# A mixture-of-experts stage: equal strips in a tile, earlier routing, nine row buffers, plain partner gathers

## What was changed

A tile of 128 slots now holds four strips of 32, one of each expert of the unit; before it held 96 slots of one expert and 32 of the fourth. ReLU's output is then one regular pattern, written by one instruction. The routing of groups 2 and 3 goes ahead of group 0's normalisation on VectorE, and on TensorE between the up-projections that run ahead (group 3's matrix products stay behind unit 0). There are nine units' buffers instead of eight: three units run ahead and three beside; the last buffer row lies where the squares were written, and these go elsewhere. The last group's partners are gathered into the four buffers and added by VectorE, and all of them go ahead of the result rows of group 2. VectorE's work on the outputs of groups 1 and 2 is placed later within the last group.

```diff
-NR = 8
+NR = 9
...
-          "h18 h19 h20 h21 y16 y17 h22 y18 y19 h23 y20 y21 y22 y23 y24 y25 y26 y27 y28 y29 y30 y31").split()
+          "h18 h19 h20 h21 h22 h23 y16 y17 y18 y19 y20 y21 y22 y23 y24 y25 y26 y27 y28 y29 y30 y31").split()
...
     pe.wait_ge(R["map_read"], h + 1)
     for j in range(TPB):
-        last = nc.tensor.matmul(bank[ROWS:P, j * 3 * NB:(j + 1) * 3 * NB], R["ident"][0:ROWS, 32 * j:32 * j + 32],
-                                W.MAP[:, :, :, EB - 1], start=True, stop=True)
+        for g in range(EB):
+            last = nc.tensor.matmul(bank[32 * g:32 * g + 32, j * 3 * NB:(j + 1) * 3 * NB],
+                                    R["ident"][0:ROWS, 32 * j:32 * j + 32], W.MAP[:, :, :, g], start=True, stop=True)
...
-        ring = [HS[:, t, :] for t in range(NT)] + [spare[:, t * FF:(t + 1) * FF] for t in range(NR * TPB - NT)]
+        ring = [HS[:, t, :] for t in range(NT)] + [spare[:, t * FF:(t + 1) * FF] for t in range(NR * TPB - NT - 1)]
+        ring.append(R["SO"][:].rearrange("p t d -> p (t d)"))
...
                 if h == GR - 1:
-                    sp.wait_ge(add_done, (GR - 2) * NT)
+                    sp.wait_ge(add_done, (GR - 1) * NT)
...
             results(12, 16)
-            partners_added(18, 22)
-            results(16, 18)
-            partners_added(22, 23)
-            results(18, 20)
-            partners_added(23, 24)
+            partners(18, 24)
+            results(16, 20)
             results(20, 24)
...
-                    experts = [n % NB * EB + (j if q < 3 else EB - 1) for q in range(4)]
+                    experts = range(n % NB * EB, (n % NB + 1) * EB)
...
+            def routes(h):
+                pe.wait_ge(R["hot_done"], 2 * (h + 1))
+                if h == GR - 1:
+                    pe.wait_ge(R["rows_done"], h)
+                map_products(nc, R, W, pM, h, range(2 * GT))
+                last_products(nc, pe, R, W, pM, h)
...
             for m in range(NU):
-                for n in ahead_of(m):
+                for n in ahead_of(m)[0:1]:
                     up(n)
-                if m % NB == 0:
-                    for c in range(FC):
-                        h_transposes(m, c)
                 if m == 0:
                     pe.wait_ge(R["pf_done"], 2)
                     for h in (2, 3):
                         for i in range(GT):
                             position_products(nc, R, W, pY[h - 2], h, i)
+                for n in ahead_of(m)[1:]:
+                    up(n)
+                if m == 0:
+                    routes(2)
+                if m % NB == 0:
+                    for c in range(FC):
+                        h_transposes(m, c)
...
-                if m < 2:
-                    pe.wait_ge(R["hot_done"], 2 * (m + 3))
-                    if m:
-                        pe.wait_ge(R["rows_done"], GR - 1)
-                    map_products(nc, R, W, pM, m + 2, range(2 * GT))
-                    last_products(nc, pe, R, W, pM, m + 2)
+                if m == 0:
+                    routes(3)
...
-                    src = pN[k % 2][:, 0:TPB * P].rearrange("p (j s) -> p j s", j=TPB)
-                    for cols, slots in ((slice(0, TPB * ROWS), slice(0, ROWS)), (slice(TPB * ROWS, EB * ROWS), slice(ROWS, P))):
-                        r = nc.scalar.activation(HT[c][:, cols].rearrange("p (j s) -> p j s", j=TPB), src[:, :, slots],
-                                                 ACT.Relu, bias=lnh[:, 1, h, c:c + 1], scale=lnh[:, 0, h, c:c + 1])
-                    r.then_inc(ht_done, 1)
+                    src = pN[k % 2][:, 0:TPB * P].rearrange("p (j g s) -> p j g s", j=TPB, g=EB)
+                    nc.scalar.activation(HT[c][:].rearrange("p (g j s) -> p j g s", g=EB, j=TPB), src,
+                                         ACT.Relu, bias=lnh[:, 1, h, c:c + 1], scale=lnh[:, 0, h, c:c + 1]
+                                         ).then_inc(ht_done, 1)
...
             def added(m):
-                if m // NB == GR - 1:
-                    return
...
-            normed(0)
             choice.prefixes()
             choice.positions(2, pY[0])
             choice.positions(3, pY[1])
             choice.gates()
-            normed(1)
             choice.values()
-            normed(2)
             choice.spread(2)
-            result(0)
             choice.map_rows(2, pM)
             choice.last_rows(2, pM)
+            normed(0)
             choice.spread(3)
+            normed(1)
+            normed(2)
+            result(0)
+            choice.map_rows(3, pM)
+            choice.last_rows(3, pM)
...
```

More of the change, by code:

```diff
@@ L1236, in gates @@
         c.mark(nc.vector.tensor_tensor(W.g[:, :, 1], W.zs, self.EX[:, :, NE], ALU.mult))
-        c.run(nc.vector.tensor_scalar(W.base, self.quarter, 32.0, None, ALU.mult))
+        c.run(nc.vector.tensor_scalar(W.base, self.quarter, -64.0, None, ALU.mult))
         c.mark(nc.vector.scalar_tensor_tensor(W.base, self.eidx, float(ROWS), W.base, ALU.mult, ALU.add))
@@ L1246, in values @@
         c.mark(nc.vector.tensor_tensor(W.g, W.g, W.valid, ALU.mult))
-        c.mark(nc.vector.tensor_scalar(W.row, W.sl, 63.5, 1.0, ALU.is_lt, ALU.add))
-        c.mark(nc.vector.tensor_scalar(W.low, W.sl, 31.5, None, ALU.is_lt))
+        c.mark(nc.vector.tensor_scalar(W.row, W.sl, 63.5, None, ALU.is_gt))
+        c.mark(nc.vector.tensor_scalar(W.low, W.sl, 31.5, None, ALU.is_gt))
         c.run(nc.vector.tensor_tensor(W.base, W.base, W.sl, ALU.add))
@@ L1251, in values @@
         c.run(nc.vector.tensor_tensor(W.row, W.row, W.low, ALU.add))
-        c.mark(nc.vector.tensor_scalar(W.gs, W.gs, 1e-9, None, ALU.max))
-        c.run(nc.vector.scalar_tensor_tensor(W.row, self.quarter, 2.5, W.row, ALU.is_gt, ALU.mult))
+        c.run(nc.vector.tensor_scalar(W.gs, W.gs, 1e-9, None, ALU.max))
         c.mark(nc.vector.reciprocal(W.gs, W.gs))
-        c.mark(nc.vector.scalar_tensor_tensor(W.row, W.row, -float(ROWS), W.base, ALU.mult, ALU.add))
+        c.mark(nc.vector.scalar_tensor_tensor(W.row, W.row, float(ROWS), W.base, ALU.mult, ALU.add))
         self.v.wait_ge(self.R["tok_done"], 2 * self.pair + 2)
@@ L1284, in map_rows @@
         self.v.wait_ge(R["map_read"], h + 1)
-        nc.vector.tensor_copy(R["IDX"][0:ROWS, h, :, :].rearrange("p q (e j) -> p q e j", j=TPB), MAP[:, 0:2, :, 0:TPB])
-        nc.vector.tensor_copy(R["G128"][0:ROWS, h, :].rearrange("p (e j) -> p e j", j=TPB), MAP[:, 2, :, 0:TPB])
         nc.vector.tensor_copy(R["G96"][0:ROWS, h, :], MAP[:, 2, :, :].rearrange("p e r -> p (e r)"))
@@ L1290, in last_rows @@
         nc, R = self.nc, self.R
-        extra = bank[ROWS:P, 0:TPB * 3 * NB].rearrange("p (j q e) -> p q e j", j=TPB, q=3)
+        slots = bank[:, 0:TPB * 3 * NB].rearrange("p (j q e) -> p q e j", j=TPB, q=3)
         self.v.wait_ge(R["last_mm"], h + 1)
-        nc.vector.tensor_copy(R["G128"][ROWS:P, h, :].rearrange("p (e j) -> p e j", j=TPB), extra[:, 2, :, :])
-        nc.vector.tensor_copy(R["IDX"][ROWS:P, h, :, :].rearrange("p q (e j) -> p q e j", j=TPB),
-                              extra[:, 0:2, :, :]).then_inc(R["rows_done"], 1)
+        nc.vector.tensor_copy(R["G128"][:, h, :].rearrange("p (e j) -> p e j", j=TPB), slots[:, 2, :, :])
+        nc.vector.tensor_copy(R["IDX"][:, h, :, :].rearrange("p q (e j) -> p q e j", j=TPB),
+                              slots[:, 0:2, :, :]).then_inc(R["rows_done"], 1)
 def position_products(nc, R, W, bank, h, i):
@@ L1809, in expert_layers @@
         W = Routes(space, 1)
-        squares = R["SO"][:].rearrange("p t d -> p (t d)")
+        squares = R["O"][:].rearrange("p t d -> p (t d)")
         free = R["EX"].rearrange("p h b r e -> p (h b r e)")[:, 0:2 * GT * (NE + 1)]
@@ L1879, in _ @@
                 h, j = m // NB, m % NB
-                if h >= 2 and 1 <= j <= 2:
-                    x_load(h - 1, j - 1)
+                if (h, j) in ((2, 1), (2, 2), (3, 1), (3, 4)):
+                    x_load(h - 1, int(j > 1))
                 for n in ahead_of(m):
@@ L1892, in _ @@
                     x_load(0, 1)
-                if h >= 2 and j < 2:
-                    x_store(h - 2, j)
+                if (h, j) in ((2, 0), (2, 1), (3, 0), (3, 3)):
+                    x_store(h - 2, int(j > 0))
             x_load(3, 0)
@@ L2098, in square @@
             def square(t):
-                if t // NT in (0, GR - 1):
+                if t < NT:
                     landed(act, R, place("h", t // NT, t % NT))
@@ L2147, in _ @@
                     std(m)
-                for n in ahead_of(m)[1:2]:
+                for n in ahead_of(m)[1:]:
                     hidden(n)
@@ L2250, in _ @@
             choice.gates()
-            normed(1)
             choice.values()
-            normed(2)
             choice.spread(2)
-            result(0)
             choice.map_rows(2, pM)
             choice.last_rows(2, pM)
+            normed(0)
             choice.spread(3)
+            normed(1)
[3 more added lines that the diff above has]
```

(43 more changed lines are left out.)

## The program it belongs to

```python
def per_group(xf, lw, lb):                       # 4 groups of 1024 tokens
    combine, dispatch = top2_dispatch(xf, Wg, C) # two experts a token, C = 86 slots an expert
    h = moe_apply(xf, combine, dispatch, W1, b1) # 128 -> 512; sums a token's two expert rows
    h = layer_norm(h, lw, lb)
    h = jax.nn.relu(h)
    return moe_apply(h, combine, dispatch, W2, b2)  # 512 -> 128, the same routes
...
out = jax.vmap(per_group)(xg, ln_hid_w, ln_hid_b)
...
return layer_norm(out + x, ln_out_w, ln_out_b)
```

## Where the time went without the edit

| what | value |
|---|---|
| median of 3 runs (lowest, highest) | 1134.74 us (1133.13, 1136.36) |
| profiled execution, time / span | 1132.77 us / 1131.0 us |
| TensorE busy in the span | 900.0 us (80%) |
| ScalarE busy | 783.8 us (69%) |
| VectorE busy | 593.1 us (52%) |
| GpSimd busy | 358.1 us (32%) |
| mean granted TensorE clock, share of full | 0.906 |

### Profiler output for the unedited kernel

The page is one execution under the profiler, slowest core; times in us unless marked ns, Lnnn a source line. Parts: engine busy times, 40 slices in busy tenths (PEclk is TensorE's granted clock), DMA queues, the critical chain, the costliest instruction groups (busy, mean ns, idle before and its releaser), DMA issues. The chain is left out here.

```text
span 1131.0 us, 19204 instructions
## 1 busy us (share of the span) xinstructions
PE 900.0 (80%) x6570; PEld 420.9 (37%) x6570; DVE 593.1 (52%) x2000; ACT 783.8 (69%) x1188; POOL 358.1 (32%) x332
## 2 busy tenths in 40 slices
PE   3856984764899999999989999998769888596750
PEld 2653663332112222222222223232257556365650
DVE  7389856896102444444455245333253237686557
ACT  1234341436999999999989999996566665675540
POOL 5312532555300000000000000213576577765743
PEclk9677986887899999999999999999979989998885
DMA  5000000247344311121211112245876655677841
GB/s 167 1 1 0 1 1 0 70 124 188 98 153 129 91 43 52 34 58 43 61 43 38 53 38 63 58 129 167 241 135 155 219 165 165 187 234 142 161 118 53
DMA packets 93691, 109.68 MB, mean 97 GB/s; under 512 B 12125, under 2 KB 66014, under 8 KB 93482
## 3 DMA queue, kind: packets, MB, share of 16 engines
q1 hardware_dynamic: 78932, 78.80, 23.2%
q0 software_dynamic: 12416, 27.80, 11.8%
q10 hardware_dynamic: 2262, 2.06, 0.6%
HBM read 68.90 MB, written 39.71 MB: 96 GB/s over the span
## 5 line engine op out<-in xcount | busy, mean ns | idle before, releaser
L1519 ACT ACTIVATE s_e<-s_ps 128x1024 f32<-128x1024 f32 x512 | 476.7, 1066 | 14.0 <-PE s_ps L1689 13.3
L1702 PE MATMUL s_acc<-s_e,s_v 128*32 128x512 f32 x2048 | 275.4, 610 | 0.7 <-ACT s_e L1519 0.7
L1135 POOL DMA_INDIRECT x_in<-x_tokens,rows_of x72 | 71.8, 998 | 461.2 <-DVE rows_of L1294 426.1
L1689 PE MATMUL s_ps<-qk 51*128 51x512 bf16 x1024 | 181.0, 389 | 23.2 <-ACT s_e L1519 9.5
L1689 PEld LDWEIGHTS s_ps<-qk 51*128 51x128 bf16 x1024 | 41.2, 93 | 273.9 <-ACT s_e L1519 255.9
L2128 ACT ACTIVATE qk<-e_pn,ln_hid 128x288 f32<-128x288 f32 x192 | 85.8, 506 | 31.2 <-PE e_pn L2024 31.2
L2040 PE MATMUL e_py<-w,qk 128*96 128x128 f32 x768 | 105.1, 285 | 0.0
L2040 PEld LDWEIGHTS e_py<-w,qk 128*96 128x96 f32 x768 | 94.6, 173 | 0.0
L2010 PE MATMUL e_ph<-w,qk 128*32 128x512 f32 x576 | 77.5, 610 | 8.5 <-ACT e_hs L2095 4.7
L2024 PE MATMUL e_pn<-ident,e_hs 128*128 128x128 f32 x216 | 41.4, 311 | 47.3 <-DVE e_hs L2184 24.0
L1135 POOL DMA_INDIRECT e_ya<-y_rows,take x64 | 65.0, 1016 | 35.0 <-issue 27.5
(11 more groups left out here) (429 smaller groups left out, 1432.2 us busy)
## 6 DMA issues: line engine op xcount, KB each, us to landing
h_rows<-e_hs SPq DMA_DIRECT2D x54, 256.0 KB, 3.6
w<-in_w SPq DMA_DIRECT2D x10, 768.0 KB, 5.8
qk<-parts_q SPq DMA_DIRECT2D x60, 96.0 KB
qk<-parts_k SPq DMA_DIRECT2D x60, 96.0 KB
h_rows<-x_res SPq DMA_DIRECT2D x18, 256.0 KB, 2.9
qk<-parts_k SPq DMA_DIRECT2D x60, 64.0 KB
parts_q<-b_parts SPq DMA_DIRECT2D x16, 192.0 KB, 2.7
parts_k<-b_parts SPq DMA_DIRECT2D x16, 192.0 KB, 2.7
```

What stands on the lines that cost most here:

```text
L1135: nc.gpsimd.indirect_dma_start(dst, None, rows, bass.IndirectOffsetOnAxis(ap=idx, axis=0), compute_op=op).then_inc(R["landed"][k % FLIGHT] ...
L1519: nc.scalar.activation(E[g % 4][:, 2 * pair:2 * pair + 2, :], pS[BUFFER["score", 2 * g + pair]][:].rearrange("p (a s) -> p a s", a=2), ACT ...
L1689: last = nc.tensor.matmul(pS[BUFFER["score", 2 * g + pair]][:, a * CH:(a + 1) * CH], K[c % 2][rows, pair, j * P:(j + 1) * P], Q[c % 2][row ...
L1702: last = nc.tensor.matmul(acc[hu % 2][32 * h:32 * h + 32, :], V4[c % 2][:, j, h, :], E[g % 4][:, h, :], start=j == 0, stop=j == TB - 1)
```

## On the chip

Faster: a run takes 1.5% less time than it did.

With the change the kernel takes 1116.67 us (median of four runs, 1114.52 to 1118.94), the kernel before 1133.93 us in the runs beside them. The ratio is 0.9849, with a 95% interval of 0.9822 to 0.9876: 17 us faster, 14 to 20 by the interval. The profiled execution took 1115.23 us, its span is 1113.4 us and the mean granted clock of TensorE 0.907. Forecast was 1100 us with a range of 1086 to 1120: the right side, inside the range, and half of the expected gain.

What follows compares the result with a forecast made beforehand. GpSimd, issuing every indirect gather, was taken as the engine that hardly rests. Waits of 8.8 and 14.5 plus 11.1 us give 34.4, less about 2 (routing), plus 2 (ReLU): 34 us, 1134.7 to about 1100; 8 in 10 between 1086 and 1120.

Steps and rivals of the forecast that it cites:

- The wait of 8.8 us for group 1's stored rows vanishes: GpSimd's standstill for the last stored hidden row of group 1, 8.8 us, should vanish nearly whole, as that row comes earlier.
- The wait of 14.5 us for group 3's stored rows vanishes nearly whole: GpSimd's standstill for the last stored hidden row of group 3, 14.5 us, should vanish nearly whole through nine row buffers.
- The plain gathers save 11.1 us on GpSimd: Last group's 18 partner gathers become plain, 1.01 instead of 1.63 us each: 11.1 us less of GpSimd.
- VectorE's 18 additions, 12.4 us, lie mostly beside other work: VectorE adds the last group's partners, 0.69 us each, 12.4 us, most beside other work, though four gather buffers wait on them.
- The routing fits the idle stretch and costs 2 us at its end: Routing put first fills VectorE's 19.9 us wait for group 0's first deviations and costs perhaps 2 us at its end.
- The wide ReLU brings 2 us: One ReLU replaces 0.59 and 0.43 us on ScalarE, shortening TensorE's waits but not GpSimd's queue; counted as 2 us.
- The tail after the last stored result stays: The stretch after the last stored result was claimed to stay as it was.
- The strongest way to a slower end: Late routing delays group 0's first products some 20 us; buffers behind VectorE leave about 11 us of gain: some 1144 us.

## Looking back

### Why the prediction was right in its side and twice too large

The main cause of the 17 us: the stored rows that GpSimd waits for come earlier. By one profiled execution of each kernel, counted from the first partner gather of group 0 (the copy of the other expert's row for each slot), group 1's first partner gather came 8.5 us earlier and group 3's 13.3 us earlier. The last group, where cheaper gathers should have brought 11 us more, became only 2.5 us shorter, because GpSimd and TensorE wait there for VectorE's queue.

Which part of the change brings how much was measured by adding the parts one after the other to the kernel with the strips and VectorE's new order alone (1133.4 us, no gain by itself). By the medians the plain gathers of the last group brought 5.3 us, the wide ReLU 5.2, the ninth buffer 2.8 and the routing put first 3.5. In the trace the ninth buffer brought the first partner gather of group 1 forward by 6.6 us, and the stretch of the last group became 3.7 us longer again. Taken away one at a time from the full change, the four parts cost about 8 us together by the medians, but 18 by the ratios to the kernel before in the same rounds; each single difference is uncertain by some 4 us. So the two pairs are clear of noise (gathers and ReLU together 9 to 10 us, ninth buffer and routing 6 to 8), the share of a single part is not, and whether the parts stand in for each other is not shown.

With the outputs of group 1's second half left unnormalised on VectorE (about 12 us of its work in the last group) the full change took 1107.6 instead of 1116.7 us. So VectorE's queue holds the last group. What the same omission would gain in the kernel before, where VectorE is less busy in that stretch, was not run.

- **The wait of 8.8 us for group 1's stored rows vanishes: right.** It measured 0.8 us. From group 0's first partner gather to group 1's the trace has 63.6 instead of 72.0 us.
- **The wait of 14.5 us for group 3's stored rows vanishes nearly whole: the first step that failed.** It is still 6.9 us. I added up the waits of one queue, 8.8 and 14.5 us. But when GpSimd gets through its queue earlier, it only stands longer before the same row; what counts is how much earlier that row is stored. Group 3's first partner gather came 13.3 us earlier, counted from group 0's first, where the sum had 23.3 us.
- **The plain gathers save 11.1 us on GpSimd: the second step that failed.** The saving is there (1.03 instead of 1.65 us of GpSimd each), but the stretch of the last group became only 2.5 us shorter: GpSimd now waits 12.3 us for VectorE to free the buffers, and 6.6 us of that stand on the chain that ended last. Where rows come later, with eight buffers, the old routing and the split ReLU, the plain gathers shorten the last group by 5.6 us and the kernel by 5.3; GpSimd's waits for VectorE in that run were 8.9 us instead of 12.3, which fits, but that they are the whole reason was only argued.
- **VectorE's 18 additions, 12.4 us, lie mostly beside other work: wrong.** Their own size is right (0.69 us each). They stand in one queue with the output work of earlier groups; in the last group VectorE was busy 53.6 of 67 us, before 36.1 of 69.7. The prediction named the danger, that the buffers wait on VectorE, and gave it no price in its sum. The price is seen in the 12.3 us of GpSimd's waits and in TensorE's stops of 2.89 and 6.05 us, and in the 9 us that came back when 12 us of VectorE's other work were left out.
- **The routing fits the idle stretch and costs 2 us at its end: right.** Group 0's first reciprocal came 14.8 us after its first partner gather instead of 13.7 us, 1.1 us later, and VectorE's idle time of 19.9 us was filled. It also moved the position and map products within TensorE's stream of group 0, which I did not count; with the routing alone put back the kernel took 1120.2 us, 3.5 more by the medians, and 1.4 by one trace of each.
- **The wide ReLU brings 2 us: its size is not told apart from noise.** One instruction of 664 ns replaces two of 586 and 425 ns that overlap; the busy time of the line falls from 85.8 to 63.0 us, which is 237 ns a pair, and that of ScalarE as a whole by 22.4 us. Undone in the full change it cost 0.5 us by the medians, added where rows come later 3.5 to 5.2 us, each uncertain by some 4 us. The Trainium skill ("ScalarE: Activation LUTs", "What ACT_TABLE_LOAD costs") gives an activation a fixed part of 186 ns, 93 ns more for each scale or bias that is read as one value per partition, 0.833 ns an element, and 93 ns of overlap between neighbours. By it the merge saves 280 ns, an estimate; the trace agrees in kind and has 237 ns. The line before, from the page of the profile:

```profile
L2128 ACT ACTIVATE qk<-e_pn,ln_hid 128x288 f32<-128x288 f32 x192 | 85.8, 506 | 31.2 <-PE e_pn L2024 31.2
```

- **The tail after the last stored result stays: right,** 35.3 us both times.
- **The strongest way to a slower end** joined a late routing with buffers that wait on VectorE. The first did not happen; the second did, and is the 12.3 us of GpSimd's waiting.

What stays open: how the gain divides among the four parts, and whether another order keeps the 9 us with all outputs computed. Two such orders lie near and were not tried. In the kernel before, the first normalisation of group 1's second half began at 1025.47 us, ahead of the last group's partner gathers; the change moved it in among the additions. And a ReLU that does not stand behind a sum of squares on ScalarE would not wait for VectorE's additions.

### What to carry to other kernels

The idle times before one engine's instructions don't add up to a gain: for each, ask when the row that ends it will be there, and move only that. When work goes from a DMA to an engine, price its whole queue in that stretch, not the new instructions, and look at who frees the buffers. When a change has several parts, compare each run with the kernel before in the same round: the costs of single parts here sum to 8 us by medians of different rounds and to 18 by ratios, so neither sum says whether the parts stand in for each other. The time between two events in a trace says more: it showed the last group giving back 3.7 us of the 8.6 that the ninth buffer had won before it.

### What the runs showed of the hardware

An indirect gather that accumulates in the DMA holds GpSimd for 1.65 us, a plain one of the same size for 1.03 us. The stop of 6.05 us on TensorE also costs clock behind it. By the busy time of stretches after (duration, then busy us and count of TensorE, its weight loads, VectorE, ScalarE and GpSimd, then granted clock and DMA), TensorE was busy 4.67 of 6 us at a granted clock of 1.00 from 1044 us, did nothing from 1050.7 to 1056.6 us, and then had 0.50, the lower of its two levels (1.2 GHz), for 3.4 us.

```profile
1044.00:1050.00 6.00, 4.67 (x44) 4.66 (x45) 5.83 (x18) 4.48 (x11) 4.67 (x4) 1.00 0.65 180
1050.70:1056.60 5.90, 0.00 (x0) 0.00 (x0) 5.52 (x19) 1.26 (x4) 4.38 (x6) 0.77 0.19 50
1056.60:1060.00 3.40, 3.33 (x18) 3.32 (x19) 3.17 (x8) 2.66 (x8) 2.79 (x3) 0.50 0.27 64
```

Three transposes took 0.90 us there, and 0.55 us at 1045.33 us.
